# An attention and feed-forward layer on eight cores: three buffers for the first LayerNorm's tiles, a y tile over the h sums, and LayerNorm work spread anew over the unit

### What does this kernel compute?

```python
def layernorm(x):  # over 1024, eps 1e-5
    return (x - mean(x)) / sqrt(var(x) + eps)

def attn(x):       # 16 heads of 64; a head uses every 4th row of a segment of 512
    Q, K, V = x @ Wq + bq, x @ Wk + bk, x @ Wv + bv
    # split: rows of 4 b segments, heads h with h % 4 == r take the rows s with s % 4 == r
    scores = einsum('bnshd,bnshd->bnsh', Qs, Ks) / 8      # row by row, no pair of rows
    probs = softmax(scores, axis=2)                       # over the 128 rows of a segment
    out = zeros; out[those rows, those heads] = probs[..., None] * Vs
    return out @ Wo + bo

def ffn(x):        # int weights, scale 1/127; hidden size 3072
    h = silu(x @ wg.T) * (x @ wu.T)
    return h @ wd.T

x = x + layernorm(attn(layernorm(x)))      # x: (32, 2048, 1024) float32
x = x + layernorm(ffn(layernorm(x)))
```

### What does the change do?

- The first LayerNorm's tiles from unit 3 on use the slots 3, 0, 2, 3 of xh, not slot 3 alone. Slots 0 and 2 are also used by the attention, so tiles 1 and 2 wait for its scores and its last product; tile 3 waits for the transpose of tile 0.
- The second tile of y (j = 1) lies in yx, over the first part of hx, and waits for no store; the next unit's first sums wait for its store instead. The three extra sums lie in hx in another order.
- VectorE's LayerNorm steps are moved: two of the four ln1 of a unit go into the down products of the unit before, ln2, x2 and ln3 go later by about one group.
- GpSimd does l3 one tile at a time, and from unit 4 on ahead of the reload of the projection weights.
- ScalarE evicts c12 ahead of the second tile of the third LayerNorm.
- Small tiles are packed closer, and the DMA scratch is 4096 bytes, not 2048.

```diff
-    nc = bass.Bass("TRN2", target_bir_lowering=False, dynamic_dma_scratch_size=2048)
+    nc = bass.Bass("TRN2", target_bir_lowering=False, dynamic_dma_scratch_size=4096)
...
+        with contextlib.ExitStack() as pctx:
+            yx = pctx.enter_context(nc.sbuf_tensor("yx", [128, 5 * 256], F32))
+            ident = pctx.enter_context(nc.sbuf_tensor("ident", [128, 128], BF16))
+
         hx = E(nc.sbuf_tensor("hx", [128, 3 * HP * 128], BF16))
...
         def x1_slot(u, j):
-            return xh_slot(3 if u > 2 else j)
+            return xh_slot((3, 0, 2, 3)[j] if u > 2 else j)
...
         def y_row(p, j):
-            o = D * ((0, 1, 1, 0)[j] if p else j % 2)
+            if p and j == 1:
+                return yx[:, 256:1280]
+            o = D * (j == 2 if p else j % 2)
             return y[:, o:o + D]
 
         def y_free(p, j):
             if p == 0:
                 return (d_f[j - 2], 16) if j >= 2 else None
-            if j in (1, 3):
-                return d_f[1 if j == 1 else 0], 16 * (p + 1)
-            return d_f[(3 if j == 0 else 2) if p > 1 else (2 if j == 0 else 3)], 16 * p
+            if j == 1:
+                return None
+            if j == 3:
+                return d_f[0], 16 * (p + 1)
+            return d_f[(1 if p > 1 else 3) if j == 2 else (3 if p > 1 else 2)], 16 * p
...
         def h_extra(n, pairs):
-            return ... (1, 2, 3).index(n) ...
+            return ... (3, 1, 2).index(n) ...
...
(GpSimd, one unit)
                     if p >= ST and more:
                         l2(a, 0, 2)
                         l2(a, 2, 2)
-                        if reload:
-                            eng.wait_ge(t_w, 8 * a + 8)
-                            eng.wait_ge(*gu_done(p))
-                            for i in range(3):
-                                load_proj((a + 1) // 4, i)
-                            load_wo((a + 1) // 4)
-                        l3(a, 0, 2)
-                        l3(a, 2, 2)
+                        for j in range(4):
+                            l3(a, j, 1)
...
-                    if p < ST and reload:
+                    if reload:
                         eng.wait_ge(t_w, 8 * a + 8)
                         eng.wait_ge(*gu_done(p))
                         for i in range(3):
...
(VectorE, groups)
                         if p + 2 < units:
-                            for j in ((0, 1), (2,), (3,))[m] if m < 3 else ():
-                                ln1(p + 2, j)
+                            if m < 2:
+                                ln1(p + 2, m + 2)
...
                             if m == 6:
-                                ln2(a, 2)
+                                ln2(a, 1)
+                            if m == 7:
+                                ln2(a, 3)
                                 x2(a, 0)
-                            if m == 7:
-                                x2(a, 1)
-                                ln3(a, 0)
...
-                            if m == 5:
-                                ln2(a, 1)
                             if m == 6:
-                                ln2(a, 3)
+                                ln2(a, 2)
...
(VectorE, first_sums)
+                    if p > 1:
+                        eng.wait_ge(d_f[place(p, 1)], 16 * p)
                     for n in H_SUMS[0]:
...
(VectorE, comb_c11; the same edit in ScalarE's c12_evict)
-                    eng.wait_ge(*y_free(p, s))
+                    if s == 0:
+                        eng.wait_ge(*y_free(p, s))
...
(VectorE, downs)
                     if rest:
-                        x2(a, 2)
-                        ln3(a, 1)
+                        ln3(a, 0)
+                        x2(a, 1)
                     comb_u(p, 0)
                     if rest:
-                        x2(a, 3)
-                        ln3(a, 2)
+                        ln3(a, 1)
+                        x2(a, 2)
                     comb_w(p, 0)
                     if rest:
+                        ln3(a, 2)
+                        x2(a, 3)
                         ln3(a, 3)
+                    comb_wr(p, 0)
                     second_sum(p, 1)
-                    comb_wr(p, 0)
                     comb_c11(p, 0)
...
                         xs_sums(a)
+                    if p + 3 < units:
+                        ln1(p + 3, 0)
                     comb_wr(p, 1)
+                    if p + 3 < units:
+                        ln1(p + 3, 1)
                     comb_c11(p, 1)
...
(VectorE, units 1 to 3)
-                        if p and 3 <= k < 7 and p + 2 < units:
+                        if p and (3 if p == 1 else 5) <= k < 7 and p + 2 < units:
                             ln1(p + 2, k - 3)
...
(ScalarE, x1_apply)
-                    if a > 2 and j:
-                        eng.wait_ge(d_t1[j - 1], 16 * (a - 1))
-                    elif a == 3:
+                    if a > 2 and j == 1:
+                        eng.wait_ge(t_s, 2 * a)
+                    if a > 2 and j == 2:
+                        eng.wait_ge(v_a, 2 * a)
+                    if a > 2 and j == 3:
+                        eng.wait_ge(d_t1[0], 16 * (a - 1))
+                    if a == 3 and j == 0:
                         eng.wait_ge(t_t, turn(1, 1, 3) + 1)
-                    elif a > 3:
+                    if a > 3 and j == 0:
                         eng.wait_ge(d_t3[3], 16 * (a - 3))
...
(ScalarE, x3_apply)
-                    if j == 3 and 2 <= a < units - 1:
-                        eng.wait_ge(d_t1[3], 16 * a)
+                    if j != 1 and 2 <= a < units - 1:
+                        eng.wait_ge(d_t1[j or 1], 16 * a)
...
(ScalarE, downs, units from 4 on)
                         r_copy(p, 0)
                         x3(a, 0)
+                        c12_evict(p, 0)
                         x3(a, 1)
-                        c12_evict(p, 0)
                     c21_evict(p, 0)
```

More of the change, by code:

```diff
@@ L58 @@
 MV3, VE3, R3, T3, NM3 = 48, 56, 60, 64, 68
[L59 to L62, removed]
+MV4, VE4, R4, T4, B4 = 72, VE1, 80, 84, 88
+HALF = 92
+STATS = 96
 def build_nc(units=UNITS):
-    nc = bass.Bass("TRN2", target_bir_lowering=False, dynamic_dma_scratch_size=2048)
+    nc = bass.Bass("TRN2", target_bir_lowering=False, dynamic_dma_scratch_size=4096)
     x_d = nc.dram_tensor("x", [4, 2048, D], F32, kind="ExternalInput").ap()
@@ L106, in build_nc @@
         bqkv = E(nc.sbuf_tensor("bqkv_sb", [128, 24], F32))
-        ident = E(nc.sbuf_tensor("ident", [128, 128], BF16))
         blk = E(nc.sbuf_tensor("blk", [128, 128], BF16))
         stats = E(nc.sbuf_tensor("stats", [128, STATS], F32))
-        smx = E(nc.sbuf_tensor("smx", [128, 24], F32))
+        smx = E(nc.sbuf_tensor("smx", [128, 8], F32))
         bn = E(nc.sbuf_tensor("bn", [128, 24], F32))
@@ L392, in h_extra @@
         def h_extra(n, pairs):
-            return hx[:].rearrange("p (n q t) -> p n q t", n=3, t=128)[:, (1, 2, 3).index(n), pairs, :]
+            return hx[:].rearrange("p (n q t) -> p n q t", n=3, t=128)[:, (3, 1, 2).index(n), pairs, :]
         def w_part(k, pairs):
@@ L1103, in sub_max @@
                     s = s_bank(a, ch)[:].rearrange("p (n s) -> p n s", s=128)
-                    mx = smx[:, 12 * ch:12 * ch + 4]
+                    mx = smx[:, 4 * ch:4 * ch + 4]
                     eng.wait_ge(t_s, 2 * a + ch + 1)
@@ L1110, in attn @@
                 def attn(a, ch):
-                    sm = smx[:, 12 * ch + 4:12 * ch + 8]
-                    rs = smx[:, 12 * ch + 8:12 * ch + 12]
+                    sm = smx[:, 4 * ch:4 * ch + 4]
                     eng.wait_ge(a_e, 2 * a + ch + 1)
@@ L1115, in attn @@
                     step()
-                    eng.reciprocal(rs, sm).then_inc(v_ch, 1)
+                    eng.reciprocal(sm, sm).then_inc(v_ch, 1)
                     step()
@@ L1120, in attn @@
                         ve, ee = att(1, a, ch)[:, 128 * n:128 * n + 128], att(2, a, ch)[:, 128 * n:128 * n + 128]
-                        ins = eng.scalar_tensor_tensor(ve, ee, rs[:, n:n + 1], ve, ALU.mult, ALU.mult)
+                        ins = eng.scalar_tensor_tensor(ve, ee, sm[:, n:n + 1], ve, ALU.mult, ALU.mult)
                     ins.then_inc(v_a, 1)
@@ L1760, in _ @@
                 eng.wait_ge(v_one, 1)
-                eng.activation(st(IDLE, 4), st(HALF, 4), AF.Exp)
+                eng.activation(st(T4, 4), st(HALF, 4), AF.Exp)
                 for j in range(4):
```

### What does the profiler show before the change?

One profiled execution on the slowest core, in us unless ns is written; L12 is line 12 of the kernel. 1 busy time (PEld: TensorE's weight loads), 2 busy tenths in 40 slices (PEclk: granted clock), 3 DMA queues, 4 the chain that ended last, 5 costly groups with the idle time before them and its releaser, 6 DMA issues.

```text
span 2402.0 us, 43106 instructions; the slowest of 8 cores (2354.5 to 2402.0 us)
## 1 busy us (share of the span) xinstructions
PE 2143.5 (89%) x12411; PEld 1224.2 (51%) x12618; DVE 1557.5 (65%) x3028; ACT 736.9 (31%) x1121; POOL 367.2 (15%) x834
## 2 busy tenths in 40 slices
PE   6896889869889899988989999899899989999997
PEld 4443334324336556454655646465464655656473
DVE  5532664534656868767686776868577776858764
ACT  3322222212224233242323424242242423333321
POOL 4221112112011020201102020111202111020201
PEclk9998999979899999999999999999999999999998
DMA  9899896996767879788797978879887896986682
GB/s 188 138 201 203 166 224 121 199 217 118 185 188 188 250 176 252 183 216 237 172 252 174 246 176 216 241 182 264 185 231 183 213 252 168 254 175 205 149 258 36
DMA packets 310054, 473.24 MB, mean 197 GB/s; under 512 B 139712, under 2 KB 143808, under 8 KB 309824
## 3 DMA queue, kind: packets, MB, share of 16 engines
q1 hardware_dynamic: 165632, 354.49, 48.3%
q0 software_dynamic: 25344, 85.99, 23.2%
q10 hardware_dynamic: 118848, 29.98, 9.4%
HBM read 407.45 MB, written 85.98 MB: 205 GB/s over the span
## 4 chain that ended last, share of the span: by engine, by line
PE 38%; DVE 19%; DMA 16%; issue 10%; ACT 7%; ACTq 5%; POOL 4%; DVEq 1%; POOLq 0%; SPq 0%
DMA xT<-xh 11%; PE pf L842 7%; PE pa L729 5%; PE pf L941 5%; PE pa L941 4%; PE pf L826 4%; PE pf L853 4%; PE pf L830 4%; DVE bn L1075 3%; ACTq L1574 3%; DVE bn L1076 3%; PE pa L842 3%; ACT xh L1541 3%; DMA out<-y 2%; DVE uw L1199 2%
## 5 line engine op out<-in xcount | busy, mean ns | idle before, releaser
L842 PE MATMUL pf<-xs,gu 128*128 128x256 bf16 x3072 | 387.1, 274 | 32.4 <-DVE h L1227 32.2
L853 PE MATMUL pf<-xT,gu 128*128 128x512 bf16 x1473 | 353.1, 379 | 3.3
L842 PEld LDWEIGHTS pf<-xs,gu 128*128 128x128 bf16 x3072 | 298.9, 98 | 100.8 <-issue 53.8
L559 POOL TENSOR_SCALAR stats<-stats 128x1 f32<-128x1 f32 (+2 forms) x155 | 47.7, 308 | 1593.6 <-DVE stats L1078 1589.6
L853 PEld LDWEIGHTS pf<-xT,gu 128*128 128x128 bf16 x1536 | 150.5, 98 | 156.9 <-issue 0.3
L941 PE MATMUL pa<-wd_sb,h 128*128 128x512 bf16 x694 | 167.1, 391 | 35.1 <-DVE uw L1349 33.1
L1639 ACT ACTIVATE silu<-uw 128x256 bf16<-128x256 f32 x192 | 80.0, 417 | 330.2 <-DVE uw L1222 149.2
L1163 DVE TENSOR_TENSOR h<-silu,pf 128x512 bf16<-128x512 bf16 x96 | 65.9, 687 | 176.1 <-PE pf L830 97.6
L729 PE MATMUL pa<-xT,wqkv_sb 128*128 128x512 bf16 x708 | 166.3, 379 | 5.3 <-DMA xT<-xh 1.5
L941 PE MATMUL pa<-wx,hx 128*128 128x512 bf16 x538 | 132.5, 404 | 36.8 <-ACT y L1711 36.7
L941 PE MATMUL pf<-wd_sb,h 128*128 128x512 bf16 x704 | 159.3, 379 | 0.8
(11 more groups left out here) (130 smaller groups left out, 3335.1 us busy)
## 6 DMA issues: line engine op xcount, KB each, us to landing
gu<-scr_s SPq DMA_DIRECT2D x672, 256.0 KB, 4.1
x<-x SPq DMA_DIRECT2D x120, 512.0 KB, 5.8
gu<-scr_gu SPq DMA_DIRECT2D x192, 256.0 KB, 4.0
out<-x SPq DMA_DIRECT2D x64, 512.0 KB, 4.9
out<-y POOLq DMA_DIRECT2D x64, 512.0 KB, 6.8
gu<-wgu POOLq DMA_DIRECT2D x48, 512.0 KB, 12.9
wqkv_sb<-wqkv POOLq DMA_DIRECT2D x12, 512.0 KB, 12.6
gux<-wgu POOLq DMA_DIRECT2D x12, 512.0 KB, 8.6
```

Of the source, the lines that this page charges most:

```text
L842: ins = eng.matmul(bank[:, 256 * g:256 * g + 256], w[:, o:o + 128], rhs[:, c, :], start=(i < 3 and g == 0 and c == 0), stop=(c == 3), skip ...
L853: ins = eng.matmul(bank[:], w[:, 128 * kc:128 * kc + 128], half(xT3, kc), start=(kc == 0), stop=(kc == KC - 1))
```

### How long did it take before?

| | |
|---|---|
| time, median of 3 runs | 2400.58 us (2391.36 to 2404.84) |
| profiled execution, its own time | 2403.52 us |
| its span on the slowest core (core 0) | 2402.0 us |
| spans of the 8 cores | 2354.5 to 2402.0 us |
| TensorE busy (matmuls) | 2143.5 us, 89% |
| VectorE busy | 1557.5 us, 65% |
| ScalarE busy | 736.9 us, 31% |
| GpSimd busy | 367.2 us, 15% |
| mean granted clock of TensorE, core 0 | 0.965 |

### What was expected?

TensorE was taken to bound the kernel (2143.5 us busy in a 2402.0 us span). Its shortened waits, 24 + 22 + 10 + 20 = 76 us, were taken as 60, giving 2340 us, range 2305 to 2375.

### Did it help?

The kernel now needs 2.7% less time.

The changed kernel takes 2334.57 us in the median, against 2395.97 us for the kernel before timed with it: ratio 0.9732, 95% interval 0.9684 to 0.9779. In some executions the cores of one die, or of both, show a lower granted clock (one of the four of the changed kernel, 2455.64 us, has 0.90 on one die); such executions count in the medians but are left out of all ratios. In the profiled executions the slowest core's span went from 2402.0 to 2332.2 us, the mean span of the eight cores from 2378.8 to 2312.0 us.

A forecast was written before the change was run, and what follows sets the result against it.

The forecast's parts named there:

- four of TensorE's waits: TensorE's waits before L826, before L842, behind L1227 and behind the eviction at L1711: 24 + 22 + 10 + 20 = 76 us, taken as 60.
- The waits for transposes: ScalarE's 115.8 us ahead of the first LayerNorm's tiles hold SiLU; three buffers return 24 us before L826, about 22 before L842.
- The 33.1 us that the prediction left alone: TensorE's wait before L941 behind uw stays, since in units 1 to 3 the reload and order are as before.
- The eviction at the unit's end: L1711 goes ahead of the second transpose issue but still waits for the fourth x2: 20 of 36.7 us back.
- The spread of the LayerNorm work: Group 6 loses one VectorE pass, group 7 keeps its load: about a third of 32.2 us behind L1227 goes, 10 us.
- The way to a slower kernel: x missing for early LayerNorms inside the down products: VectorE stalls 8 us in 12 units, 96 us, giving 2436 us; slower 0.05.
- The y tile, for which the prediction counted nothing: Its own tile takes the store out of the unit's end, but TensorE did not stand there; nothing counted.

### Why was the prediction right in its number and wrong in some of its terms?

The prediction summed four of TensorE's waits that the change would shorten (76 us, of which it took 60) and gave 2340 us; 2334.57 us were measured.

**The main cause.** Two parts of the change make the gain, and alone they give about the same: the three buffers for the first LayerNorm's tiles, and the order at the unit's end (ScalarE's eviction of c12, a quarter of the down projection's result, ahead of the second tile of the third LayerNorm, GpSimd's third LayerNorm one tile at a time and ahead of its weight loads). Alone in the kernel before, the buffers gave a ratio of 0.9883 (0.9838 to 0.9928) and the order 0.9888 (0.9838 to 0.9937). The change without its new spread of VectorE's LayerNorm work gave 0.9700 (0.9658 to 0.9741), and with it 0.9732 (0.9684 to 0.9779). The two parts sum to 2.3%; the 3.0% of the change without the spread are within the intervals of that. What each is worth inside the whole is less well known: with the one buffer put back into the changed kernel the ratio was 0.9797 (0.9758 to 0.9837), 0.65% above the changed kernel, while the mean span of the cores grew by 30.0 us; the order was not taken out of the whole.

That the two together give if anything more than their sum fits TensorE's waits. Each alone lengthened a wait that the other shortens: the buffers alone took the wait behind the eviction from 39.7 to 44.1 us, the order alone that behind the tile uw from 31.9 to 36.7. And there is a small third cause, which was not tried by itself. Near the start GpSimd issues 12 loads of down-projection weights. In the kernel before (core 0) it issues five and then waits 2.35 to 3.17 us ahead of each of the other seven, the first of them shown here; in the changed kernel (core 6) the 12 go out in one go:

```profile
35.36 0.53 POOL L550 DMA_DIRECT2D wd_sb<-wd  x1 [2.36 <-issue]
```

```profile
30.55 6.39 POOL L557 DMA_DIRECT2D wd_sb<-wd  x12
```

GpSimd's LayerNorm factors stand behind these loads, and TensorE's wait for the third LayerNorm's first tiles fell from 7.5 us in the mean to 2.0. Both are seen in all three kernels that have the larger DMA scratch and the closer packing of small tiles, and in none of the five without them, so one of these two is the likely cause, rather the scratch, since GpSimd's idle time stands ahead of DMA issues; no run separates them. The y tile inside the whole was not tried by itself.

**The waits for transposes: right in mechanism, but more came back.** The prediction said that ScalarE's 115.8 us of waiting for transposes hold the SiLU, and that 24 us of TensorE's waits in units 1 to 3 (gate and up behind h, L826) and 22 in the later units (gate and up behind the tile uw, L842) hang on that. With three buffers that waiting of ScalarE was gone. On core 0, which the prediction reckoned with, the two waits fell by 17.2 and 26.4 us, 43.6 against its 46; in the mean of the cores by 16.3 and 16.5, since the wait behind uw was 41.1 us on core 0 and 31.9 in the mean. But the time is not kept in full: in all three kernels with the buffers TensorE waits 10 to 14 us for weight blocks read back from HBM (scr_s) and 5 to 8 us for those that GpSimd loads, against at most 2 us for the first and none for the second in the five with one buffer. The 33.1 us that the prediction left alone, in the down projection of units 1 to 3, stayed: 31.1 us in the mean before, 31.8 after.

**The eviction at the unit's end: the mis-sized term.** The prediction said that moving the eviction ahead of the second transpose gives 20 of TensorE's 36.7 us behind it, since it must still wait for the fourth x2 (the last tile of the attention added to x). That wait fell by 31.3 us in the mean, to 0.8 us a unit in the changed kernel. What the prediction did not see is that the reload of the projection weights goes on holding a transpose: in unit 6 the issue that took 7.96 us at the second tile takes 10.69 us at the fourth, and the copy behind it keeps TensorE waiting 8.4 us in unit 6 and 10.0 us in unit 10 (core 6). That new wait, before the second half of the down products, is 22.6 us in the mean, so the net is 8.7 us.

**The spread of the LayerNorm work: wrong.** The prediction counted 10 us for a lighter group 6 of gate and up, in TensorE's wait for a product that VectorE makes late in each group (for quarter 12, L842 behind h). That wait did fall, by 11.2 us with the spread alone and by 17.6 in the whole; the buffers, too, gave 9.9 there by themselves. But the spread pushes VectorE's steps at the unit's end later, and with them the eviction: alone behind two tiles of the third LayerNorm, whose means come later (27.4 us more of waiting in the mean), in the whole behind the fourth x2 (8.4 us against none). Alone it made the kernel slower, 1.0108 (1.0066 to 1.0149), and undoing it in the changed kernel cost nothing clear of the noise (0.9700 without it, 0.9732 with it). The failed step is that a VectorE pass taken out of a group was counted as a gain, and not followed to the place where it went.

**What the sum left out: the clock.** In the mean of the cores TensorE's waits fell by 213.4 - 165.3 = 48.1 us, the spans by 66.8. The rest, 18.7 us, goes with a granted clock that rose from 0.969 to 0.975: the same matmuls run faster. On the cores whose profile has all 12618 matmuls TensorE's busy time is 2148.7 us in the mean before (six cores) and 2132.2 after (six cores), 16.5 us less. With the spread alone the waits grew by 27.5 us, the spans by 41.9, and the clock fell to 0.957. How a wait costs clock is seen in the kernel before (core 0) at unit 6's down products, where TensorE waits 8.79 us for the eviction: the wait, the ten us after it, and what follows. Windows in us, then busy time and instructions of TensorE's matmuls, its weight loads, VectorE, ScalarE and GpSimd, the granted clock, the DMA share and GB/s:

```profile
1118.88:1127.68 8.80, 0.01 (x1) 0.03 (x1) 0.69 (x1) 0.74 (x2) 0.93 (x3) 0.68 1.05 284
1127.68:1137.68 10.00, 10.00 (x36) 4.03 (x37) 4.49 (x7) 2.71 (x3) 1.73 (x2) 0.77 1.10 214
1137.68:1150.00 12.32, 12.21 (x57) 5.55 (x58) 8.42 (x14) 3.68 (x4) 3.96 (x10) 1.00 0.54 71
```

While TensorE idles the clock stands at 0.68 in the mean of the stretch, between its two levels (1.2 and 2.4 GHz). In the ten us after it TensorE is busy again and has 0.77 of the clock, and only then all of it. The longest wait, 22.8 us in unit 2, which the change left, shows the same with 0.61 and 0.71. By the page "TensorE: Matmul & The Clock Gate" of the Trainium skill (Part 1: The HAM clock gate) the throttled state is the default and activity releases it; these stretches agree.

So the number came out near the forecast in part by luck, because errors ran against each other. In the mean of the cores the four waits fell by 16.3 + 16.5 + 17.6 + 31.3 = 81.7 us, against the 76 counted on core 0; 22.6 us came back behind the reload and 10.8 and 5.9 us for weight blocks, 39.3 us where 16 had been taken off for that and for cores that waited less. That leaves 42.4 us, not 60. The clock, which was not counted, gave 18.7 us, and the start, which was not counted either, 5.5: 66.6 of the 66.8 us by which the mean span fell.

**The way to a slower kernel** was VectorE waiting for x in the early LayerNorms inside the down products. It did not come: on core 6 VectorE waited 18.7 us for x ahead of its row statistics before, and 18.2 us after (us, times, longest):

```profile
DVE bn L1075 <- DMA x<-x: 18.7, 4, 10.6
```

```profile
DVE bn L1075 <- DMA x<-x: 18.2, 3, 9.5
```

The y tile, for which the prediction counted nothing, gave nothing: 1.0007 (0.9986 to 1.0028) alone.

### What carries over to other kernels?

When an engine in order feeds the busiest one, look for what in its list waits for a DMA and has others behind it: more buffers and a step moved ahead of a slow issue were each worth over 1% here when tried alone, while freeing an engine where nobody stood (the y tile) was worth nothing. Work that is moved must be followed to where it goes: the same spread of VectorE's steps cost 1.1% with the old order on ScalarE and nothing clear of the noise with the new one. And a burst of loads that holds an engine's in-order queue did not go away here when it was put later; ask which step it will hold next.

### What did the runs show of the hardware?

A DMA transpose that takes ScalarE 1.25 us to issue in the median took far longer once after each of the three reloads of the projection weights, four loads of 512 KB issued by GpSimd: 18.86, 7.96 and 7.46 us in the kernel before (core 0), 18.29, 10.69 and 12.61 us in the changed one (core 6). It began 1.5 to 10 us after the last of the four issues, and ScalarE's instructions behind it started only when it was done. It is not the projection weights alone: in the changed kernel (core 6) transposes of the first LayerNorm took 7.98 and 9.83 us about 6 and 4 us after GpSimd had issued four loads of gate and up weights. Over the kernel before, line 1574 (core 0) has these durations in ns, least, median and most:

```profile
L1574 ACTq DMA_TRANSPOSE xT<-xh x56: 1247/1249/18864, 353.7 to 2251.8; - x56
```

What in the queues makes it wait is not shown by these traces. Nor is it settled why the buffers bring waits for weight blocks; only that they come with the buffers and go without them.
